# Transposing a chunk's keys by DMA instead of on TensorE, and moving two quantisation passes, in a gated-attention and ternary-FFN layer on eight cores

## The diff under test

1. The 8 transposes of a chunk's keys (TensorE to PSUM, then a VectorE copy, each waiting for the one before) become 8 transposing DMAs of 128x128 bf16, issued by SyncE's queue once the keys are prepared and the previous chunk's matmuls are done. TensorE waits for all 8 before the first state update.
2. The one loop over heads becomes two: first the scores and outputs of all heads (own groups only), then the state updates of all heads.
3. The bf16 copy of the state, before one 128x256 cast per head, becomes one 128x2048 cast per chunk, and VectorE waits for its own previous instruction before each state addition.
4. In the FFN, the quantisation of the activations stands behind the small broadcasts and behind the first weight loads in program order. In the down projection of the second group, TensorE waits for the 16 quantised tiles that the next 16 matmuls read, and no more for all 64.

```diff
         def chunk_body(ci):
             ob = o_bf2[ci % 2]
+            p.wait("sync", "VE", prep_ve[ci])
+            if ci > 0:
+                p.wait("sync", "PE", body_pe[ci - 1])
+            else:
+                p.wait("sync", "PE")
+            for hh in range(H):
+                p.op("sync", lambda h, hh=hh: h.dma_start(
+                    out=ke3m[:, hh:hh + 1, :], in_=ke3_t[:, hh, :], transpose=True),
+                    [("KTR", 16)])
+            ktr = p.val("KTR")
             p.wait("tensor", "VE", prep_ve[ci])
-            cp_ve = [None] * H
-            for hh in range(H):
-                half = hh % 2
-                if hh >= 1:
-                    p.wait("tensor", "VE", cp_ve[hh - 1])
-                pe(lambda h, hh=hh, half=half: h.transpose(
-                    out=psT[:, half * 128:(half + 1) * 128], in_=ke3_t[:, hh, :],
-                    identity=idb_t[:]))
-                p.wait("vector", "PE")
-                ve(lambda h, hh=hh, half=half: h.tensor_copy(
-                    out=ke3m[:, hh, :], in_=psT[:, half * 128:(half + 1) * 128]))
-                cp_ve[hh] = p.val("VE")
-            for hh in range(H):
-                bi = 4 + (hh % 2)
-                if own:
+            if own:
+                for hh in range(H):
+                    bi = 4 + (hh % 2)
                     bank = take_bank(bi)
                     pe(lambda h, hh=hh, b=bank: h.matmul(
                         out=b[:, 0:128], lhsT=ke3_t[:, hh, :], rhs=qd_t[:, hh, :],
...
                     done_bank(bi, ["AC"])
+            p.wait("tensor", "KTR", ktr)
+            for hh in range(H):
+                bi = 4 + (hh % 2)
                 bank = take_bank(bi)
                 pe(lambda h, hh=hh, ci=ci, b=bank: h.matmul(
                     out=b[:, 0:256], lhsT=ke3m[:, hh, :],
                     rhs=v_tm[:, ci, hh * 256:(hh + 1) * 256], start=True, stop=True))
                 p.wait("vector", "PE")
+                p.wait("vector", "VE")
                 ve(lambda h, hh=hh, b=bank: h.tensor_tensor(
                     out=tmpS[:], in0=S_f[:, hh * 256:(hh + 1) * 256], in1=b[:, 0:256],
                     op=OP.add))
...
-                p.wait("vector", "VE")
-                ve(lambda h, hh=hh: h.tensor_copy(
-                    out=S_bf[:, hh * 256:(hh + 1) * 256],
-                    in_=S_f[:, hh * 256:(hh + 1) * 256]))
+            p.wait("vector", "VE")
+            ve(lambda h: h.tensor_copy(out=S_bf[:], in_=S_f[:]))
...
-    def quant_tiles(tiles, idx, n):
+    def quant_tiles(tiles, idx, n, marks=None):
...
+            if marks is not None and (w0 + 2) % 16 == 0:
+                marks[(w0 + 2) // 16 - 1] = p.val("VE")
         p.wait("vector", "VE")
...
-        quant_tiles(tiles2, idx2, 16)
-        p.wait("tensor", "VE")
...
         for i in range(look):
             gu_load(i)
+        quant_tiles(tiles2, idx2, 16)
+        p.wait("tensor", "VE")
         if first:
             gu_quant(0)
...
-        quant_tiles(tiles8, idx8, 64)
-        p.wait("tensor", "VE")
...
                 p.wait("tensor", f"WFL{m % 2}", wfl_d[m])
+                p.wait("tensor", "VE", qmark[qtr])
...
         for i in range(look_d):
             dn_load(i)
+        qmark = [None] * 4
+        quant_tiles(tiles8, idx8, 64, marks=qmark)
         if first:
             dn_quant(0)
```

## The program it belongs to

```python
def _chunked_gla(q, k, v, gk):          # chunks of 128 tokens, 8 heads, dk 128, dv 256
    gkc = jnp.cumsum(gk, axis=-2)
    qd = q * jnp.exp(gkc)
    kd = k * jnp.exp(gkc[..., -1:, :] - gkc)
    A = jnp.einsum('bhnid,bhnjd->bhnij', qd, k * jnp.exp(-gkc))
    o_intra = jnp.einsum('bhnij,bhnjv->bhniv', jnp.where(mask, A, 0.0), v)
    def step(S, inp):
        qd_c, kd_c, v_c, dl = inp
        o1 = jnp.einsum('bhcd,bhdv->bhcv', qd_c, S)
        S = dl[..., :, None] * S + jnp.einsum('bhcd,bhcv->bhdv', kd_c, v_c)
        return (S, o1)
...
def act_quant(x):
    scale = 127.0 / jnp.clip(jnp.max(jnp.abs(x), axis=-1, keepdims=True), EPS)
    q = jnp.clip(jnp.round(x * scale), -128.0, 127.0) / scale
    return x + jax.lax.stop_gradient(q - x)
def h_bitlinear(x, w):
    return jnp.einsum('bsh,oh->bso', act_quant(fwht(x)), weight_quant(w))
gate = h_bitlinear(hidden_states, w_gate)
up = h_bitlinear(hidden_states, w_up)
return h_bitlinear(jax.nn.silu(gate) * up, w_down)
```

## The kernel as it stood

| | before |
|---|---|
| time, median of 2 runs | 5628.4 us |
| the profiled execution's own time | 5621.7 us |
| its span | 5620.2 us, cores 5567.1 to 5620.2 us |
| granted TensorE clock, mean over the span, by core | 0.727 to 0.733 |
| PE busy | 2486.4 us (44%) |
| DVE busy | 1992.6 us (35%) |
| ACT busy | 1757.2 us (31%) |
| DMA share in the chain that ended last | 29% |
| DVE, PE, ACT share in that chain | 27%, 21%, 13% |

### One profiled run, no edit

One profiled execution on the slowest core, in us unless ns is written; L12 is line 12 of the kernel. 1 busy time (PEld: TensorE's weight loads), 2 busy tenths in 40 slices (PEclk: granted clock), 3 DMA queues, 4 the chain that ended last, 5 costly groups with the idle time before them and its releaser, 6 DMA issues.

```text
span 5620.2 us, 34303 instructions; the slowest of 8 cores (5567.1 to 5620.2 us)
## 1 busy us (share of the span) xinstructions
PE 2486.4 (44%) x9712; PEld 980.5 (17%) x9712; DVE 1992.6 (35%) x3571; ACT 1757.2 (31%) x1918; POOL 570.0 (10%) x782
## 2 busy tenths in 40 slices
PE   2515345513455214166666600036623999300096
PEld 0202111201122101022222200012211444100032
DVE  1040310132201332633333399532245222696501
ACT  1223232421323223266666600346631000201300
POOL 0101011100011000100000152000010000340000
PEclk9857667855778557589888955568866999655598
DMA  6947568813598325177777400048831444000043
GB/s 96 152 71 125 85 106 148 150 23 64 90 152 150 57 30 105 46 231 247 250 249 257 157 0 1 0 144 256 263 116 42 140 141 142 16 0 1 8 148 129
DMA packets 257720, 644.79 MB, mean 115 GB/s; under 512 B 136528, under 2 KB 136672, under 8 KB 230912
## 3 DMA queue, kind: packets, MB, share of 16 engines
q0 software_dynamic: 81280, 310.69, 26.5%
q1 hardware_dynamic: 157824, 231.24, 14.9%
q10 hardware_dynamic: 18432, 100.67, 5.8%
HBM read 705.12 MB, written 109.05 MB: 145 GB/s over the span
## 4 chain that ended last, share of the span: by engine, by line
DMA 29%; DVE 27%; PE 21%; ACT 13%; issue 9%; DVEq 1%; SPq 0%; ACTq 0%; POOL 0%; PEldq 0%; POOLq 0%
PE ps L1110 9%; DMA v_tm<-pool 8%; PE ps L1239 5%; DVE P L872 4%; DMA tern_g<-tern_s 4%; ACT aq_s L844 4%; DMA sw<-wut 2%; ACT tern_s L840 2%; DVE tern_s L850 2%; DMA sw<-wdt 2%; PE ps L408 2%; DVE qt L976 2%; ACT qa L980 2%; PE ps L725 2%; DVE P L881 2%
## 5 line engine op out<-in xcount | busy, mean ns | idle before, releaser
L1110 PE MATMUL ps<-tm_buf,tern_s 128*128 128x512 f16 x2816 | 908.9, 403 | 290.3 <-DVE tern_s L850 264.5
L408 PE MATMUL ps<-xlnT,wbA 128*128 128x512 bf16 x2304 | 607.9, 427 | 401.2 <-DVE pool L487 181.6
L368 ACT ACTIVATE sw<-sw 128x2048 bf16<-128x2048 bf16 x192 | 366.4, 1909 | 665.8 <-DMA sw<-wgt 238.2
L1110 PE MATMUL ps<-bsp,tern_s 128*128 128x512 f16 x1280 | 517.8, 405 | 0.0
L1239 PE MATMUL ps<-P,tern_s 128*128 128x512 f16 x1856 | 487.7, 410 | 63.7 <-DVE tern_s L850 56.1
L850 DVE TENSOR_TENSOR tern_s<-tern_s,aq_s 128x2048 bf16<-128x2048 bf16 x192 | 235.2, 1225 | 786.4 <-ACT aq_s L844 786.2
L840 ACT ACTIVATE tern_s<-wfb,nshalf 128x2048 bf16<-128x2048 f32 x192 | 383.7, 1999 | 295.0 <-PE ps L1239 100.9
L980 ACT ACTIVATE qa<-qt 128x512 bf16<-128x512 f32 x160 | 92.0, 622 | 1030.1 <-DVE qt L976 1030.1
L1110 PEld LDWEIGHTS ps<-tm_buf,tern_s 128*128 128x128 bf16 x2816 | 274.0, 102 | 709.2 <-issue 458.6
L844 ACT ACTIVATE aq_s<-wfb,shalf 128x2048 bf16<-128x2048 f32 x192 | 381.6, 1988 | 0.0
L408 PEld LDWEIGHTS ps<-xlnT,wbA 128*128 128x128 bf16 x2304 | 239.5, 107 | 768.7 <-issue 577.4
(11 more groups left out here) (231 smaller groups left out, 3074.9 us busy)
## 6 DMA issues: line engine op xcount, KB each, us to landing
wfb<-wgt SPq DMA_DIRECT2D x64, 1024.0 KB, 6.8
wfb<-wut SPq DMA_DIRECT2D x64, 1024.0 KB, 7.3
wfb<-wdt ACTq DMA_DIRECT2D x64, 1024.0 KB, 6.4
sw<-wgt POOLq DMA_DIRECT2D x64, 512.0 KB, 9.0
wbA<-wv POOLq DMA_DIRECT2D x64, 512.0 KB, 9.8
sw<-wut POOLq DMA_DIRECT2D x64, 512.0 KB, 9.2
sw<-wdt POOLq DMA_DIRECT2D x64, 512.0 KB, 9.3
tern_g<-tern_s POOLq DMA_DIRECT2D x64, 512.0 KB, 6.8
```

Source lines behind the costliest of these rows:

```text
L368: ac(lambda h, sl=slot, c=m * NPM + u: h.activation(out=sw_b[sl][:], in_=sw_b[sl][:], func=AF.Abs, accum_out=scol[:, c:c + 1]))
L408: pe(lambda h, sl=slot, j=j, b=bank, st=(j == 0): h.matmul(out=b[:, 0:512], lhsT=wbA[sl][:, j, :], rhs=xlnT[:, j, :], start=st, stop=(j == ...
L1110: pe(lambda h, sl=ts, j=j, b=bank, st=(j == 0): h.matmul(out=b[:, 0:512], lhsT=tern_s[sl][:, j, :], rhs=tiles2[idx2[j]], start=st, stop=(j ...
```

## Forecast, written ahead of the run

No engine is full where the change acts: a chain of small steps between TensorE, VectorE and a queue sets the time. Prefix +54, own chunks -88 and FFN -10 us sum to -44, giving 5584 us, range 5535 to 5650.

## Measured

New time over old: 0.9917, so faster.

The changed kernel took 5585.8 us (median of 12 runs, 5567.8 to 5631.6) against 5631.9 us before (11 runs). The ratio is 0.9917, 95% interval 0.9893 to 0.9941: 46 us, 0.8%, faster. The forecast was 5584 us in a range of 5535 to 5650.

A forecast was written before the change was run, and what follows sets the result against it.

The forecast's parts named there:

- The prefix loss: Prefix chunks: eight transposing DMAs take some 12.5 us where TensorE's transposes took 5.8, +6.7 us a chunk, +54 us for 8.
- the strongest way to the other side: Transposing DMAs queue behind weight reads, 25 us per chunk, also holding up own chunks: 5745 us; slower by over 2%: 0.09.
- The own gain: Own chunks: about 5 us of transposes leave the path, split loops and cast take 22 us for 33; -88 us for 8.
- 22 us to an own chunk's two loops and the cast: Own chunk: scores' loop 12 us, state loop 8 us, wide cast about 2 us, in place of 33 us.
- The FFN: Second group's down projection: two weight blocks, 32 matmuls, before quantisation ends; at 29 matmuls in 9.1 us, -10 us.
- +4 us against -4: FFN's first group: broadcasts no longer hide under the weights' Sign passes, +4 us; three loads start earlier, -4 us.
- the sum, -44 us: Whole kernel: prefix +54, own chunks -88 and FFN -10 us, giving 5584 us.

## Review

### Why the prediction was right, and which terms were mis-sized

The kernel became 46 us faster because two effects of opposite sign met, both in the chunks of the attention. Own chunks, which compute outputs, became 100 us shorter together. Prefix chunks, which only update the state, became 55 us longer. The FFN part gave nothing that can be told from scatter. The larger part of the own chunks' gain, 58 us, came with the one loop over heads becoming two: with all transposes left on TensorE the kernel took 5570.2 us, and with the transposing DMAs but one loop 5659.7 us, against 5638.3 us for the kernel before beside them.

**The prefix loss, forecast +54 us, measured +55.3.** The forecast took 1.15 us for each of eight issues in a row, 2.4 us for the last landing and 2 us for traffic beside it: 12.5 us in place of 5.8. The trace has 12.0 us in each group's first chunk and 12.8 to 15.1 in the others, on the mean 13.3 in place of 5.9: the issues follow each other every 1.27 us and not every 1.15. That is +58.6 us over 8 chunks; the one wide cast of the state took 3.3 us of it back, which the forecast had not counted here. So the closeness of 54 to 55.3 is partly luck. That the loss is real was shown by putting the prefix's transposes back on TensorE alone: the prefix chunks went from 225.2 to 172.8 us, and the kernel took 5555.9 us. That it is made mostly of issues was shown by asking for the same data in one DMA instead of eight: the wait fell to 4.0 us a chunk and the kernel to 5531.9 us, 0.981 of the kernel before. What the forecast named as the strongest way to the other side, the small DMAs stuck behind the weight reads for 25 us a chunk, did not come: no prefix chunk waited longer than 16.6 us on any core. The time of an issue is the same 1.23 us for 128x128 and for 128x1024. The Trainium skill (VectorE: DVE Perf Modes, section The three transpose paths) gives 390 ns for a 128x128 transpose on TensorE and 1309 ns by DMA. The trace agrees in the order and not in the figures: 263 ns on TensorE, though 0.74 us a head with the copy and both waits, and by DMA 1.23 us for the issue and 2.3 us at the least from issue to landing. And the experiment shows that the DMA's time isn't to be multiplied by the number of blocks: with eight blocks in one DMA, 3.1 us from issue to landing, the wait from keys to first state addition was 4.0 us, less than the 5.9 us with TensorE's chain.

**The own gain, forecast -88 us, measured -100.** Two parts of it can be told apart. First, the transposes left the path: the stretch before the first mask (VectorE's masking of the first head's scores) fell from 43.1 to 1.1 us over 8 chunks, 42 us, for which the forecast had about 40. The DMAs are issued behind the output's transposing DMA, run while VectorE waits 13 us for that one, and finish before the end of the scores' loop; only in the first chunk of a group, where nothing precedes them, is about 1 us of waiting left. Second, the one loop over heads became two: from the first mask to the last cast of the state to bf16 it fell from 220.4 to 162.4 us, 58 us. In the one loop a head took 3.42 us, because the state matmul of a head waited for ScalarE's eviction of the same PSUM bank, and the next head's mask waited on VectorE behind the state update. In two loops a head takes 1.34 and 0.99 us. The split and the wide cast, with all transposes back on TensorE, kept the 58 us and took 5570.2 us; the DMAs and the wide cast, with one loop, took 5659.7 us, 0.4% slower than before. So the loop split is the larger cause of the gain, and the move to DMA without it is a loss. How much of the 58 us is the cast's was not run by itself. An estimate from the traces: it took 0.33 us off a head in the one loop (3.42 to 3.09), about 11 us over 8 chunks with the cost of the wide cast taken off, and 3.3 us where only state updates run, so the split has some 47 to 55 us.

What was mis-sized by 12 us here: the forecast charged 22 us to an own chunk's two loops and the cast, and it was 20.3 (162.4 / 8 from the first mask). It had taken 1.5 us a head for the scores' loop, from the first head in the old trace (1189.83 to 1191.33), where nothing of the next head overlaps; the next scores in fact start as the matmuls before them drain, 1.34 us apart. And it had guessed 2 us for a cast of 128x2048 that takes 1.23 us. What the loop waited for, it had named rightly.

**The FFN, forecast -10 us, measured -1.9 us, and not separable from scatter.** The two weight blocks were in fact done early in the changed kernel, 32 matmuls per core before the quantisation ended, as the forecast had it. The step that failed was their price. The forecast took the rate of the old phase's first 29 matmuls, 9.1 us, which ran partly at the lower clock, as the kernel before shows (core 7; for each window its length, then busy time and instructions of each engine, granted clock, DMA share, GB/s):

```profile
5331.00:5341.00 10.00, 10.00 (x32) 3.76 (x32) 0.69 (x1) 0.00 (x0) 0.00 (x0) 0.68 0.17 52
5341.00:5360.00 19.00, 17.80 (x81) 7.52 (x80) 0.69 (x1) 0.00 (x0) 0.00 (x0) 1.00 0.45 145
```

The stretch from the last quantisation to the last down matmul became 5.5 us shorter (245.1 to 239.6). The blocks left start as cold as the first ones did:

```profile
5300.16 0.76 DVE L996 TENSOR_TENSOR P<-qp,qv 128x512 f16<-128x512 bf16 x2
5300.95 2.72 PE L1240 MATMUL ps<-P,tern_s 128*128 128x512 f16 x6 [94.84 <-DVE P L996]
...
5306.23 3.40 PE L1240 MATMUL ps<-P,tern_s 128*128 128x512 f16 x15
...
5310.24 6.42 PE L1240 MATMUL ps<-P,tern_s 128*128 128x512 f16 x29
```

This is the changed kernel's timeline at the end of that quantisation (core 4). TensorE had been idle for 94.84 us, and its first 6 matmuls take 2.72 us, 0.45 each; 29 matmuls ten microseconds later take 6.42 us, 0.22 each. Its windows say the same, 0.67 of full speed at first and then 1.00, where 0.5 of it is 1.2 GHz and 1.00 is 2.4:

```profile
5300.90:5306.00 5.10, 5.05 (x16) 1.98 (x17) 0.02 (x1) 0.00 (x0) 0.00 (x0) 0.67 0.11 44
5306.00:5310.00 4.00, 3.63 (x17) 1.47 (x16) 0.26 (x1) 0.00 (x0) 0.00 (x0) 1.00 0.37 131
```

So what the two blocks take from the phase is 32 matmuls at 0.22 us, 7 us, and not at 0.31. The forecast also left out the small broadcasts of this group. They used to run between the quantisation and the first matmul, so that it started 2.9 us after the quantisation's end; now it starts 0.4 us after it. But the broadcasts stand ahead of the quantisation instead and lengthen that stretch by 3.7 us (328.4 to 332.1).

The 7 and the 2.5 us would have made the phase more than 5.5 us shorter, but in this trace TensorE waited longer within it. Adding up, for each core, what gaps of over 0.6 us between two matmuls of this phase have above the 0.215 us of a full-speed matmul gives 14.0 us before and 19.2 us after, on the mean. These gaps end mostly with a weight block's landing, in the kernel before (first row) as in the changed one:

```profile
PE ps L1239 <- DMA tern_s<-tern_d: 13.8, 24, 1.7
PE ps L1240 <- DMA tern_s<-tern_d: 14.4, 23, 1.4
PE ps L1240 <- DVE dfm L1251: 2.8, 3, 1.1
```

(TensorE's waits in this phase, core 7: us in total, times, longest us.) The change can't be made answerable for them: the other kernels with the same FFN part have 10.8 to 20.9 us of such gaps. In the first group, for which the forecast had set +4 us against -4, little moved: the stretch up to the first gate matmul grew by 1.0 us, the one up to the first down matmul shrank by 0.6. With the FFN part alone on the old attention, the FFN took 3419.8 us against 3418.1.

The change stayed under 2% for the reason given, a loss in the prefix chunks against a gain in the own ones. That the sum, -44 us, came so close to the measured -46 is partly luck: the own chunks gave 12 us more than forecast and the FFN 8 us less.

### What to carry to other kernels

When a loop body holds two chains that share a PSUM bank and an engine's order, count the waits that one puts into the other before changing an engine: splitting the loop, with one wide cast in place of eight, gave 58 us here while the transposes stayed where they were. The issue of a transposing DMA took 1.23 us here for 128x128 as for 128x1024, so batch the blocks into one; eight in a row pay only where something else covers them. A change applied to every chunk is worth pricing once for each kind of chunk, as the same edits lost 7 us in one kind and won 12.5 in the other.

### What the runs showed that was not expected

- The issue of a transposing DMA took 1.232 us for 128x128 and 1.233 us for 128x1024 (medians), and eight heads in one DMA landed in 3.1 us. I had expected about 4 us for that landing.
- With the transposes back on TensorE beside the split loops, the wait from keys to first state addition was 6.8 us and not the 5.9 us of the kernel before, since there the first state matmul waited for the last of the eight VectorE copies, and before the change it ran beside it. That is why 58 us were expected and 52 came back.
- With the transposing DMAs and one loop over heads, a head took 3.09 us and not the 3.42 of the kernel before: the cast of each head had been part of the loop's chain. The first state matmul of the later own chunks came 1.2 us later than before, since the DMAs were not always done, and the two about cancelled.
